# Expert slots moved from a phase of their own into the attention columns of a one-core attention and expert kernel

### What is the reference?

```python
xn = _layernorm(x, axis=-1)
x = x + attention(xn) + experts(xn)
# attention, per head: scores = q.k (8 features and 32 rotary ones), causal mask
w = jax.nn.softmax(scores, axis=-1)
attn = jnp.einsum('bhqk,bkhd->bqhd', w, v).reshape(Bb, Tt, D_MODEL)
return attn @ W_o
# experts, K = 2 of E = 8, inner width 256
topv, topi = jax.lax.top_k(xt @ Wg.T, K)
w = jax.nn.softmax(topv, axis=-1)
g = jnp.einsum('th,efh->etf', xt, W1) + b1[:, None, :]
v = jnp.einsum('th,efh->etf', xt, W2) + b2[:, None, :]
h = jax.nn.silu(g) * v
eo = jnp.einsum('etf,ehf->eth', h, W3) + b3[:, None, :]
out = jnp.einsum('eth,te->th', eo, comb)
```

### What does the change do?

The loop between columns 47 and 48 goes. Its work becomes ring jobs of three kinds, spread over columns 28 to 81: "turn" (transpose two slots), "up" (one slot), "down" (two slots). For an "up" ScalarE reads the gate's bank, halves it and takes its tanh; VectorE reads the value's bank and adds the bias; GpSimd makes three products or sums of 128x512 that give the hidden rows. ScalarE copies the result of "down", and every four slots are stored to memory. The gathers move from columns 48 to 79, one in a column, to columns 83 to 93, three in a column; GpSimd does them in order with the masks of those columns. The first output store moves behind all columns. The product of probabilities and values, which went in two halves of a column's queries, now goes in one run.

```diff
-MID = GPB * NCOL
+PAIRS = SLOTS // 2
+XS, YS, TH, STORE = 8, 8, 4, 4
 SCATTER0 = 10
-XT0 = 29
-
-
-def spread(start):
+EXPERT0, EXPERT1 = 28, 82
+GATHER0 = EXPERT1 + 1
+
+
+def spread(start, k):
 
     out, m, n = {}, 0, start
     while m < TOPK * NT:
-        k = 2 if start < MID else 1
         out[n] = list(range(m, min(m + k, TOPK * NT)))
         m += k
         n += 1
     return out
 
 
-SCATTERS, GATHERS = spread(SCATTER0), spread(MID)
+SCATTERS, GATHERS = spread(SCATTER0, 2), spread(GATHER0, 3)
 SCATTERED = max(SCATTERS) + 1
+assert SCATTERED <= EXPERT0 and max(GATHERS) < NG * NCOL and PAIRS % 2 == 0
...
-ACT_TAKES = ("turn", "aT", "cT")
+ACT_TAKES = ("turn", "aT", "cT", "down", "up")
+DVE_TAKES = ("max1", "max2", "mT", "oT", "wo", "count", "up")
+WIDE = ("max1", "max2", "mT", "up")
...
+def expert_items():
+
+    out = [("turn", 0)]
+    for p in range(PAIRS):
+        if p + 1 < PAIRS:
+            out.append(("turn", p + 1))
+        out += [("up", 2 * p), ("up", 2 * p + 1)]
+        if p:
+            out.append(("down", p - 1))
+    out.append(("down", PAIRS - 1))
+    return out
+
...
+            def store_rows(s):
+
+                sp.dma_start(ybuf[s * SLOT:(s + STORE) * SLOT, :].rearrange("(h p) d -> p h d", p=PART),
+                             ys[:, s % YS:s % YS + STORE].rearrange("p s (h d) -> p (s h) d", d=D)
+                             ).then_inc(stored, 16)
...
-                if n == MID:
-                    for s in range(0, SLOTS, 4):
-                        sp.wait_ge(y_done, 2 + s + 4)
-                        sp.dma_start(ybuf[s * SLOT:(s + 4) * SLOT, :].rearrange("(h p) d -> p h d", p=PART),
-                                     ys[:, s:s + 4].rearrange("p s (h d) -> p (s h) d", d=D)).then_inc(stored, 16)
-                if n == NG * NCOL - NCOL:
-                    store_out(0)
...
+                    if item[0] == "down" and item[1] % 2:
+                        wait_taken(sp, ring_at[item])
+                        store_rows(2 * (item[1] - 1))
+            for b in range(B):
                 store_out(b)
             sp.wait_ge(out_sem, 16 * NC)
...
+            def hidden(s):
+
+                h, k = hid[:, s % TH], s % 2
+                v, r = v_rows[:, k], ring_at["up", s]
+                pool.wait_ge(ring_act, sum(by_act[:r + 1]))
+                pool.wait_ge(ring_done, sum(by_dve[:r + 1]))
+                pool.tensor_tensor(v, v, x_half[:, k], ALU.mult).then_inc(gated, 1)
+                pool.wait_ge(gated, s + 1)
+                pool.wait_ge(tanh_done, s + 1)
+                pool.tensor_tensor(h, h, v, ALU.mult).then_inc(turned, 1)
+                pool.wait_ge(turned, s + 1)
+                pool.tensor_tensor(h, h, v, ALU.add).then_inc(hid_done, 1)
...
+                for item in slots[n]:
+                    if item[0] == "up":
+                        hidden(item[1])
...
+            def gates(s, r):
+
+                k = s % 2
+                if s == 0:
+                    act.wait_ge(table_ready, 1)
+                if s >= 2:
+                    act.wait_ge(gated, s - 1)
                 for j in range(FJ):
-                    ins = act.activation(silu[:, k, j, :], bank(k, j * SLOT, (j + 1) * SLOT), ACT.Silu,
-                                         bias=b1_e[:, k, j:j + 1], scale=IA1)
-                ins.then_inc(silu_done, 1)
+                    ins = act.activation(x_half[:, k, j], bank(ring_bank(r), j * SLOT, (j + 1) * SLOT), ACT.Identity,
+                                         bias=b1_t[:, j, s:s + 1], scale=IA1)
+                ins.then_inc(ring_act, 1)
+                act.wait_ge(ring_act, sum(by_act[:r + 1]))
+                act.activation(hid[:, s % TH], x_half[:, k], ACT.Tanh).then_inc(tanh_done, 1)
 
...
+                    elif item[0] == "down":
+                        s = 2 * item[1]
+                        if s >= YS:
+                            act.wait_ge(stored, 16 * ((s - YS) // STORE + 1))
+                        ins = act.activation(ys[:, s % YS:s % YS + 2, :].rearrange("p s n -> p (s n)"), bank(b0),
+                                             ACT.Copy)
...
+            def down(p, b0):
+
+                pe.wait_ge(hid_done, 2 * p + 2)
...
-            def prob_values(n, half):
+            def prob_values(n):
...
-                tiles = (BANK - at) // PART
-
-                middle = at if kt == 0 else at + (tiles + 1) // 2 * PART
-                a, z = ((at, middle), (middle, BANK))[half]
-                if a == z:
-                    return
                 pe.wait_ge(exp_done, exps(n + 1))
...
-                    mm = pe.matmul(bank(7, a, z, p0=32 * j, p1=32 * j + HD + 1),
-                                   v_aug[:, tile, G4 * (g % GPB) + j, :], probs[:, n % 3, j, a:z],
+                    mm = pe.matmul(bank(7, at, BANK, p0=32 * j, p1=32 * j + HD + 1),
+                                   v_aug[:, tile, G4 * (g % GPB) + j, :], probs[:, n % 3, j, at:BANK],
                                    start=(kt == 0), stop=(kt == TPC * (c + 1) - 1))
-                if z == BANK:
-                    mm.then_inc(pv_done, 1)
+                mm.then_inc(pv_done, 1)
...
-                            if j % 2 == 0 and n >= 2 and n not in (MID, MID + 1):
-                                prob_values(n - 2, j // 2)
+                            if j == 1 and n >= 2:
+                                prob_values(n - 2)
                             run_ring(ring[j])
...
+            def values_of(s, b0):
+
+                k = s % 2
+                if s >= 2:
+                    dve.wait_ge(hid_done, s - 1)
...
-                    ins = dve.scalar_tensor_tensor(out=hid[:, k, j, :], in0=bank(2 + k, j * SLOT, (j + 1) * SLOT),
-                                                   scalar=b2_t[:, j, bass.ds(s, 1)], in1=silu[:, k, j, :],
-                                                   op0=ALU.add, op1=ALU.mult)
-                ins.then_inc(hid_done, 1)
...
+                    ins = dve.tensor_scalar(v_rows[:, k, j], bank(b0 + 1, j * SLOT, (j + 1) * SLOT),
+                                            b2_t[:, j, s:s + 1], None, ALU.add)
+                return ins
...
-                for m in GATHERS.get(n - 4, ()):
+                for m in GATHERS.get(n - 3, ()):
+                    mix(m)
+            for n in range(NG * NCOL, NG * NCOL + 3):
+                for m in GATHERS.get(n - 3, ()):
                     mix(m)
```

More of the change, by code:

```diff
@@ L153, with woven @@
 WIDTH = sum(BANK - col[2] + FIXED for col in columns(0)) / BANK
+def expert_items():
[8 more added lines that the diff above has]
+    return out
+def woven(a, b):
+    out, at = [], 0
+    for i, item in enumerate(b):
+        until = (2 * i + 1) * len(a) // (2 * len(b))
+        out += a[at:until] + [item]
+        at = until
+    return out + a[at:]
 def schedule():
@@ L168, in schedule @@
     slots = []
-    given = turned = wide = 0
+    experts = expert_items()
+    width = [(BANK - columns(0)[n % NCOL][2] + FIXED) / BANK for n in range(NG * NCOL)]
+    span = sum(width[EXPERT0:EXPERT1])
+    given = sent = wide = 0
     taken = sum(max_work(item) for item in first)
@@ L172, in schedule @@
     for n in range(NG * NCOL):
-        wide += (BANK - columns(0)[n % NCOL][2] + FIXED) / BANK
+        wide += width[n]
         want = group * (RAMP[n] if n < len(RAMP) else LEAD + wide / WIDTH)
@@ L181, in schedule @@
         g, k = divmod(n, NCOL)
+        if EXPERT0 <= n < EXPERT1:
+            want = round(len(experts) * sum(width[EXPERT0:n + 1]) / span)
+            here = woven(here, experts[sent:want])
+            sent = want
         if n == 6:
             here.append(("count",))
[L184 to L187, removed]
         if n == NG * NCOL - NCOL:
@@ L213, in score_banks @@
 def score_banks(slots):
-    last = max(n for n in range(NG * NCOL) if any(item[0] in ("max1", "max2", "mT") for item in slots[n]))
+    last = max(n for n in range(NG * NCOL) if any(item[0] in WIDE for item in slots[n]))
     banks, wide = [], (4, 5, 6, 0, 1)
@@ L231, in build @@
     by_act = [item[0] in ACT_TAKES for item in ring_order]
+    by_dve = [item[0] in DVE_TAKES for item in ring_order]
     def ring_bank(r):
         return 2 * (r % 2) if r < wide_ring else 2
-    mid_ring = len(first) + sum(len(s) for s in slots[:MID])
     qkbuf = nc.dram_tensor("qkbuf", [B, NH, HD, 4 * T], F16).ap()
@@ L310, in build @@
         with ExitStack() as scope:
-            hid = sb("hid", [PART, 2, FJ, SLOT], F32, scope)
-            silu = sb("silu", [PART, 2, FJ, SLOT], F32, scope)
+            x_half = sb("x_half", [PART, 2, FJ, SLOT], F32, scope)
+            v_rows = sb("v_rows", [PART, 2, FJ, SLOT], F32, scope)
         y_in = sb("y_in", [PART, YIN, D], F32)
@@ L317, in build @@
             x_rows = sb("x_rows", [PART, NT, 2 * D], F16, scope)
-        xs = sb("xs", [PART, SLOTS, 2 * SLOT], F16)
-        ys = xs[:, :, :].bitcast(F32)
+        xs = sb("xs", [PART, XS, 2 * SLOT], F16)
```

(151 more changed lines are left out.)

7 lines of the change are left out of this document (removed).

### What does the profiler show before the change?

The page is one execution under the profiler, slowest core; times in us unless marked ns, Lnnn a source line. Parts: engine busy times, 40 slices in busy tenths (PEclk is TensorE's granted clock), DMA queues, the critical chain, the costliest instruction groups (busy, mean ns, idle before and its releaser), DMA issues.

```text
span 442.6 us, 8971 instructions
## 1 busy us (share of the span) xinstructions
PE 378.4 (85%) x3272; PEld 201.4 (46%) x3273; DVE 285.2 (64%) x597; ACT 242.3 (55%) x426; POOL 121.2 (27%) x149
## 2 busy tenths in 40 slices
PE   0998676868889989993998999989999999988886
PEld 0478232323433433441447888855534334333334
DVE  4786787878898777671664555564679878881010
ACT  1356092426656556772776344363666665767840
POOL 1100362001886850220020000017036537412020
PEclk9999769869999999996899999999999999999995
DMA  8959253710371183267110111229204801101000
GB/s 290 368 215 178 47 112 70 162 22 1 75 183 47 52 187 90 60 136 107 49 47 1 47 47 47 64 81 190 39 7 94 149 17 28 39 2 49 1 25 24
DMA packets 35995, 38.21 MB, mean 86 GB/s; under 512 B 3408, under 2 KB 27608, under 8 KB 35320
## 3 DMA queue, kind: packets, MB, share of 16 engines
q1 hardware_dynamic: 33608, 32.84, 30.8%
q0 software_dynamic: 2048, 4.20, 3.9%
q10 hardware_dynamic: 304, 0.70, 0.4%
HBM read 13.48 MB, written 11.67 MB: 57 GB/s over the span
## 4 chain that ended last, share of the span: by engine, by line
PE 58%; DVE 12%; DMA 9%; issue 8%; POOL 6%; SPq 3%; ACT 3%; DVEq 0%; POOLq 0%; ACTq 0%
PE ps L981 12%; PE ps L1032 9%; PE ps L891 5%; POOL xbuf L591 5%; PE ps L841 5%; DVE maxima L1332 4%; DVE maxima L1327 4%; PE ps L901 3%; PE ps L831 3%; PE ps L832 2%; PE ps L833 2%; PE ps L892 2%; DMA xin<-xbuf 2%; PE ps L958 2%; PE ps L956 2%
## 5 line engine op out<-in xcount | busy, mean ns | idle before, releaser
L732 ACT ACTIVATE probs<-ps 128x512 f32<-128x512 f32 (+1 forms) x304 | 166.4, 577 | 109.4 <-PE ps L1032 104.9
L1327 DVE TENSOR_REDUCE maxima<-ps 128x1 f32<-128x1024 f32 (+3 forms) x128 | 128.8, 1022 | 47.6 <-PE ps L894 46.1
L613 POOL TENSOR_SCALAR_AFFINE_SELECT probs<-probs 128x512 f32<-128x512 f32 x64 | 41.1, 643 | 240.2 <-ACT probs L732 237.3
L981 PE MATMUL ps<-probs,v_aug 128*9 128x256 f32 (+2 forms) x1280 | 90.8, 364 | 5.3 <-ACT o_sb L702 2.5
L1032 PE MATMUL ps<-stack_b 122*128 122x512 f16 (+3 forms) x288 | 79.8, 331 | 0.3 <-ACT probs L732 0.2
L1332 DVE TENSOR_REDUCE maxima<-ps 128x2 f32<-128x256 f32 (+1 forms) x64 | 50.8, 822 | 15.8 <-PE ps L903 15.5
L891 PE MATMUL ps<-stack_b 120*128 120x512 f16 x96 | 37.7, 392 | 10.2 <-DVE maxima L1327 9.8
L981 PEld LDWEIGHTS ps<-probs,v_aug 128*9 128x9 f32 x1280 | 20.7, 88 | 44.9 <-issue 24.0
L675 ACT ACTIVATE silu<-ps,b_e,scales 128x256 f32<-128x256 f32 x48 | 24.5, 560 | 29.7 <-PE ps L833 29.7
L1279 DVE SCALAR_TENSOR_TENSOR hid<-ps,b_t,silu 128x256 f32<-128x256 f32 x48 | 21.0, 480 | 28.8 <-PE ps L841 24.3
L1032 PEld LDWEIGHTS ps<-stack_b 122*128 122x128 f16 x288 | 24.7, 98 | 23.1 <-issue 8.1
(11 more groups left out here) (163 smaller groups left out, 464.9 us busy)
## 6 DMA issues: line engine op xcount, KB each, us to landing
stack_b<-rope_s SPq DMA_DIRECT2D x12, 512.0 KB
xbuf<-zeros SPq DMA_DIRECT2D x1, 3072.0 KB, 21.2
stack_b<-rope_s SPq DMA_DIRECT2D x12, 256.0 KB
xin<-xbuf SPq DMA_DIRECT2D x24, 128.0 KB, 2.4
ybuf<-xs SPq DMA_DIRECT2D x6, 512.0 KB, 3.2
raw<-w SPq DMA_DIRECT2D x2, 1024.0 KB, 8.9
qkbuf<-planes SPq DMA_DIRECT2D x2, 1024.0 KB, 5.4
stack_a<-rope_s SPq DMA_DIRECT2D x6, 256.0 KB, 6.3
```

What stands on the lines that cost most here:

```text
L613: pool.affine_select(out=p, in_=p, compare_op=ALU.is_ge, fill=0.0, base=0, pattern=[[0, G4], [1, PART]], channel_multiplier=-1).then_inc(m ...
L732: act.activation(probs[:, n % 3, j0:j0 + heads, at:BANK], bank(sbank[u], 0, heads * width).rearrange("p (j n) -> p j n", j=heads), ACT.Exp ...
L981: mm = pe.matmul(bank(7, a, z, p0=32 * j, p1=32 * j + HD + 1), v_aug[:, tile, G4 * (g % GPB) + j, :], probs[:, n % 3, j, a:z], start=(kt = ...
L1327: ins = dve.tensor_reduce(maxima[:, g % 2, j, i:i + 1], ps[:, b0 * BANK:b0 * BANK + (i + 1) * PART], AX.X, ALU.max)
```

### How fast was the old version?

| what | us |
|---|---|
| median of 3 runs | 446.32 |
| lowest and highest run | 446.30, 446.41 |
| the profiled execution's own time | 444.41 |
| its span in the trace | 442.6 |
| TensorE matmul busy | 378.4 (85%) |
| VectorE busy | 285.2 (64%) |
| ScalarE busy | 242.3 (55%) |
| GpSimd busy | 121.2 (27%) |

### What did the forecast say?

The prediction took TensorE to bound the middle of the kernel. From 446.3 us it took 9 us for an earlier column 83 and added 18.4 us at the end: about 456 us, range 438 to 468 us.

### Faster or slower?

Slower: a run takes 12.9% more time than it did.

The changed kernel took 504.19 us (median of 4 runs, 501.46 to 505.36) against 446.31 us (446.12 to 446.41), 57.9 us more: a ratio of 1.129, 95% interval 1.124 to 1.133. The profiled execution took 504.13 us, with a span of 502.4 us in the trace, 59.8 us more than before.

A forecast was written before the change was run, and what follows sets the result against it.

The forecast's parts named there:

- TensorE's work stays and it sheds a little, so column 83 comes 9 us earlier: Columns before 83: TensorE, nearly always busy, keeps its work; split products, slot loads and loop ends save a little, 9 us.
- The 7 us that a whole run of the product of probabilities and values was to save: 56 split columns ahead of column 83: one run of 0.98 us replaces two halves of 0.55 us, saving 7 us.
- the wait for slot loads goes, and one for the scatters comes in its place: First turn: the 7.1 us slot-load wait goes, but starting two columns earlier it waits for the scatters about as long.
- The 2 us for entering and leaving the loop: Expert loop between the columns: no longer entering and leaving it was to give 2 us.
- The loss of 18.4 us at the end: Behind column 83: GpSimd's 32 gathers and eight masks in order, with a store wait, take 47.5 us instead of 29.1 us.
- The 2 us for the wait for the last slots' store: Behind column 83: the wait for the last store, 3.2 us and partly past by then, was to add about 2 us.
- The upper bound of 468 us: Slow case: ScalarE's three more passes per slot delay the exponentials, and TensorE's clock falls at the end, giving 468 us.
- The bound's other half, a lower clock at the end: End of the kernel, part of the 468 us case: TensorE's clock falls while it waits there; no separate size given.

### Why was the prediction wrong?

The forecast was 456 us, 10 us slower, as the sum of 9 us won before column 83 and 18.4 us lost behind it. The kernel took 504.19 us. The direction and the loss at the end were right. The middle was wrong: column 83 came 41.1 us later, not 9 us earlier.

**The main cause of the outcome** is that the expert slots' results went into TensorE's two-buffer ring, where ScalarE took them one unit (mostly one head's scores) of a column too late, behind the next exponential. With nothing changed but ScalarE's order, so that it takes them as soon as TensorE has made them, the kernel took 478.63 us in place of 504.19: 25.6 of the 57.9 us. In the trace of the changed kernel TensorE idles 58.1 us between the masks of columns 27 and 83, 29.8 us of it until ScalarE had read such a result; with ScalarE prompt it idles 34.2 us, 10.9 us of it for ScalarE. The order alone was not enough: the kernel before had it too, and TensorE waited 1.4 us for ScalarE's ring results there; it became costly with the expert jobs in the ring. The second cause is the queue of gathers at the end: alone, in the kernel that was otherwise as before, it made 446.01 into 462.51 us, 16.5 us. The two together are 42.1 of the 57.9 us; the rest, most of it in the middle, has no run that shows its cause.

**The step that failed: TensorE's work stays and it sheds a little, so column 83 comes 9 us earlier.** The work did stay (220.6 us busy between those masks against 219.2), but the step took TensorE's idle time as given and put no new wait for the ring's two buffers into the sum. TensorE's waits for ScalarE's and VectorE's results came to 44.7 us (29.8 and 14.9) where they had been 8.2. TensorE was busy for 92% of that stretch before, and so it was read as the bound. It is also a producer that may be two jobs ahead of its takers at most. The 24 "up" and 12 "down" results are new to the ring, and with the 12 "turns" they go to ScalarE, which has the exponentials ahead of them in its program. ScalarE was busy 55% of the span before, but what counts is where in its program the reading stands, not how much time it has. The Trainium skill's page "PSUM — Partial Sum Buffer" (Engine vs sequencer instructions) says that the queues of ScalarE, VectorE and GpSimd are strictly first in, first out; the trace agrees: ScalarE's copy of a turn that was ready at 311.27 us started at 312.02, behind an exponential that TensorE made possible only after it.

**The 7 us that a whole run of the product of probabilities and values was to save ahead of column 83** were worked out from durations: 0.98 us whole, 0.55 us a half. With the whole run alone the product's own busy time fell by 9.0 us in the whole execution, but TensorE's in the middle by only 4.1 us, the stretch got 0.4 us shorter, and the kernel 1.5 us faster (446.01 to 444.53). The rest came back as waits: those for VectorE, mostly for its maxima, rose from 6.8 to 10.2 us. In the changed kernel even the 4.1 us do not show, since its matmuls took 220.6 us at a granted clock of 0.95 where the same 1703 took 215.1 us at 0.98 in this run. The Trainium skill's page "Trainium Kernel Development and Optimization" (Performance Expectations) calls matmul busy time a bad measure of the distance to the roofline, because matmuls are pipelined. No run here measures that distance; that the products overlap other matmuls shows in the 9.0 us that they lost while TensorE's busy time in the whole execution fell by 3.9.

**That the wait for slot loads goes, and one for the scatters comes in its place,** was right: 7.3 us before, 7.5 us after, now at column 28.

**The 2 us for entering and leaving the loop** were sized rightly and did not come as a gain. TensorE's waits at its two ends were 1.2 and 1.0 us, and they are gone. But waits in which the profile shows nothing that TensorE waited for rose from 2.5 us, all inside the loop, to 5.0 us, 4.7 us of it ahead of "up" jobs and 2.9 us at once. What they waited for stays open.

**The loss of 18.4 us at the end** was right in its mechanism, and that it came out so close is in part luck: from the mask of column 83 to the end of the last one took 46.9 us where 47.5 were forecast, and the stretch up to the end of the kernel grew by 18.7 us. Small errors nearly cancel. The 2 us for the wait for the last slots' store did not appear, as the first gather started 0.16 us behind its mask. The gathers took 40.9 us with the pauses before them, not 40.4, there are nine masks from that of column 83 on, not eight, and the work behind the last mask took 0.9 us longer than before.

**The upper bound of 468 us** named ScalarE's extra passes, but by way of late exponentials. In the middle no idle time of TensorE's matmuls ended with an exponential; they waited for buffers. Nor did any end with one of the three products of 1.27 us on GpSimd for each slot, 91.5 us in all. The bound's other half, a lower clock at the end, did come (0.69 against 0.87), yet the end was only 18.7 us longer.

What is left open: with ScalarE taking its results at once, the middle is still 12.6 us longer than before. The trace puts 9.5 us more than before down to ScalarE's ring results, 1.6 us to VectorE's and 2.0 us to issue. Reading the gate's bank in one pass made the waits for the gate vanish and others come: the medians differ by 3.1 us, which is not clear of the spread, and the middle stayed as long, so a shorter hold on one side alone has not been shown to help. Which part of the rest the woven work must cost was not separated, and no run put prompt results and early gathers together.

### What carries over to other kernels?

When work moves from a phase of its own into a shared ring, list for each new item who takes it and what stands ahead of that in the taker's program. Where such results come often, taking each one step late can stall the producer as a shallow ring comes round, though the taker has time: here by 29.8 us, with ScalarE busy for 51% of the span. And count the work of every engine behind the point to which a queue is pushed: here 32 gathers (40.9 us with the pauses before them) and nine masks (5.8 us) filled 47 us, while TensorE waited 13.8 us for masks.

### What did the runs show of the hardware?

ScalarE's read of 128x512 from PSUM with a bias took 778 ns in one pass; two passes of 128x256 took 562 ns each by the row but 1.02 us together, so two passes cost 0.24 us more and not twice. GpSimd's product of two 128x512 operands took 1.27 us, twice its mask of the same size (0.64 us). Over the last stretch the mean granted clock was 0.69 of full speed where it had been 0.87, a mixture of its two levels, 2.4 and 1.2 GHz, and TensorE waited 13.8 us for masks there; its busy time rose from 34.3 to 39.6 us. With the gathers alone late the clock there was 0.74 and TensorE was busy 39.7 us. The tanh, at 0.63 us, stood among the exponentials without a table load between them: the whole execution has two table loads, 1.28 us each, where the kernel before had four, two of them for its loop with the silu. The Trainium skill's page "ScalarE: Activation LUTs" (Table sets: the hidden batching unit) lists tanh in the set of exp. The trace agrees: none of the 24 tanhs brought a load.
